# Order of blocks and work, mask-row loads, load queue and sum transfers in a fused attention and FP4 feed-forward kernel

### What does this kernel compute?

```python
def _attention_mc(x, Wq, Wk, Wv, Wo):
    q = _rope((x @ Wq.T) by heads)
    k = _rope((x @ Wk.T) by heads)
    v = (x @ Wv.T) by heads
    scores = jnp.einsum('bhqd,bhkd->bhqk', q, k) * scale
    scores = jnp.where(causal, scores, jnp.finfo(scores.dtype).min)
    attn = jax.nn.softmax(scores, axis=-1)
    out = jnp.einsum('bhqk,bhkd->bhqd', attn, v)
    return out.transpose(0, 2, 1, 3).reshape(B, S, D) @ Wo.T

def fp4_quant_dequant(x):          # blocks of 16 along the last dim
    scale = jnp.max(jnp.abs(xb), axis=-1, keepdims=True) / 6.0
    scale = jnp.maximum(scale, jnp.float32(1e-12))
    xn = xb / scale
    idx = jnp.searchsorted(_MID, jnp.abs(xn))
    return (_GRID[idx] * jnp.sign(xn) * scale).reshape(shape)

def fp4_linear(x, w):
    return jnp.einsum('bsk,nk->bsn', fp4_quant_dequant(x), fp4_quant_dequant(w))

xn = _layernorm(x)
h = silu(fp4_linear(xn, w_gate)) * fp4_linear(xn, w_up)
return x + _attention_mc(xn, Wq, Wk, Wv, Wo) + fp4_linear(h, w_down)
```

### What was edited?

The eight blocks go from (group, half) 00, 01, 10, 11, 21, 20, 31, 30 to 00, 10, 01, 11, 21, 20, 31, 30. All priorities, the pace shares and the lead of the maximum tiles have new values, and the two splitting steps (cast, rest) are costed and ranked anew, queries and keys apart. The mask rows of slots 0 and 1 are loaded once, right behind the input loads, under a semaphore of their own. The loads of groups 2 and 3 are issued by ScalarE and not by SyncE, and counted with 450 ns and a lag of 15 us in the scheduler. The softmax sums go straight from the accumulated tile to the compact one, without a trip through DRAM. The function load_slot is as before but takes the issuing engine, and waits for the stored mask rows no more.

```diff
@@ -111,7 +111,7 @@
 
 LN_PARTS = ((0,), (1,), tuple(range(2, GROUPS)))
 
-BLOCKS = ([(hg, qb) for hg in range(HGS - 2) for qb in range(QB)]
+BLOCKS = ([(hg, qb) for qb in range(QB) for hg in range(HGS - 2)]
           + [(hg, qb) for hg in range(HGS - 2, HGS) for qb in reversed(range(QB))])
 LAST = len(BLOCKS) - 1
 LAST_BLOCK_OF = [max(b for b, (_, block) in enumerate(BLOCKS) if block == qb) for qb in range(QB)]
@@ -125,16 +125,17 @@
 POOL_KINDS = ("h", "down", "x", "gate")
 
 
-FIRST = {("scale", "gate"): 0.171, ("scale", "x"): 0.375, ("scale", "down"): 2.929, ("scale", "h"): 4.203,
-         "mag": 2.053, "round": 0.452, "norm": 5.088, "weights": 0.513, "take": 0.206, "xq": 0.555, "gu": 0.419,
-         "silu": 0.042, "hid": 0.205, "h": 0.357, "down": 1.286, "add": 0.194, "tile": 0.615, "reduce": 0.255,
-         "score": 0.716, "x": 2.426, "kq": 1.65, "v": 3.776, "turn": 0.124, "exp": 0.718, "weigh": 0.954,
-         "proj": (1.161, 1.147)}
+FIRST = {("scale", "gate"): 2.823, ("scale", "x"): 0.02, ("scale", "down"): 2.858, ("scale", "h"): 2.22,
+         "mag": 2.607, "round": 3.836, "norm": 2.852, "weights": 0.92, "take": 0.753, "xq": 1.76, "gu": 0.026,
+         "silu": 1.043, "hid": 1.126, "h": 2.658, "down": 2.999, "add": 0.984, "tile": 1.711, "reduce": 1.101,
+         "score": 2.19, "load": 2.615, "x": 2.573, "kq": 0.02, "v": 6.453, "turn": 1.139, "exp": 1.172,
+         "weigh": 2.644, "proj": (2.846, 2.222), "mul": 1.134, "cast": 1.333, ("rest", "k"): 2.329,
+         ("rest", "q"): 9.31}
 WEIGHT = 250
 
-PACE = (0, 0.294, 0.765, 0.896)
-
-LEAD = 0.67
+PACE = (0, 0.56, 0.678, 0.785)
+
+LEAD = 0.673
 
@@ -144,8 +145,15 @@
 
 
 STACK = tuple((a, PARTS) for a in range(PARTS))
-LOADS = 2 * (len(STACK) + 1)
+LOADS = 2 * len(STACK)
 SLOTS = 3
+EARLY_EXTRAS = 2
+
+
+def loads_of(hg):
+
+    return LOADS + 2 * (EARLY_EXTRAS <= hg < SLOTS)
+
 
 ALL = "all"
 
@@ -248,14 +256,15 @@
                 deps = [(f"turn_{name}", g) if p == 0 else ("rest", name, g, 0)]
                 if p == 0 and g >= 2:
                     deps.append(("store", name, g - 2, PARTS - 1))
-                add(f"cast{p}", ("cast", name, g, p), "act", 2 * w * act_col + 100, *deps, first=0.6)
-                add(f"rest{p}", ("rest", name, g, p), "pool", 2 * w * pool_col + 100, ("cast", name, g, p), first=0.6)
+                add(f"cast{p}", ("cast", name, g, p), "act", 2 * w * 1.0 + 100, *deps, first=FIRST["cast"])
+                add(f"rest{p}", ("rest", name, g, p), "pool", 2 * w * 2.1 + 100, ("cast", name, g, p),
+                    first=FIRST["rest", name])
         for p in range(PARTS):
             for name in "kq":
                 made = ("cast", name, g, p) if p < PARTS - 1 else ("rest", name, g, PARTS - 2)
                 add(f"store{p}", ("store", name, g, p), "sp", 700.0, made, lag=2000.0)
         if g % 2:
-            for n in range(LOADS):
+            for n in range(loads_of(0)):
                 add("load", ("load", 0, g // 2, n), "sp", 700.0, ("store", "k", g, PARTS - 1),
                     ("store", "q", g, PARTS - 1), lag=5000.0, first=1.1)
 
@@ -277,7 +286,7 @@
         deps = [("h1", q[1] - 2)] if q[0] == "h" and q[1] >= 2 else []
         if q in ON_POOL:
             add("round", ("round", q), "dve", dve_ns(w, 2) + 150, ("mag", q), first=FIRST["round"])
-            add("mul", ("mul", q), "pool", w * pool_col + 100, ("round", q), *deps, first=0.5)
+            add("mul", ("mul", q), "pool", w * pool_col + 100, ("round", q), *deps, first=FIRST["mul"])
         else:
             add("round", ("round", q), "dve", dve_ns(w, 3) + 150, ("mag", q), *deps, first=FIRST["round"])
 
@@ -325,22 +334,23 @@
 
 
     for b, (hg, qb) in enumerate(BLOCKS):
-        if b == 0 or BLOCKS[b - 1][0] != hg:
+        if all(a != hg for a, _ in BLOCKS[:b]):
             if hg == 1:
                 deps = [("store", name, GROUPS - 1, p) for name in "kq" for p in range(PARTS)]
             elif hg == 2:
                 deps = [("gates", *GATE_JOBS[-1]), ("wd", WD_JOBS[-1])]
             elif hg:
                 deps = [[name for _, name in scores_at if BLOCKS[name[1]][0] == hg - SLOTS][-1]]
-            for n in range(LOADS if hg else 0):
-                add("load", ("load", hg, ALL, n), "sp", 700.0, *deps, lag=3500.0, first=1.5)
+            for n in range(loads_of(hg) if hg else 0):
+                add("load" if hg == 1 else "late_load", ("load", hg, ALL, n), "sp" if hg == 1 else "act", 450.0, *deps,
+                    lag=15000.0, first=FIRST["load"])
         for t in tiles_of(qb):
             j, keys_from, h, heads, keys, c = t
             diagonal = keys_from + keys == (j + 1) * PAIR
             behind = after_share(tiles_done / all_tiles - LEAD)
             tiles_done += heads * keys
             add("tile", ("tile", b, *t), "pe", heads * keys * pe_col + 10 + 60 * heads * diagonal,
-                ("load", hg, ALL if hg else qb, LOADS - 1), late, ("consts",), *behind, first=FIRST["tile"])
+                ("load", hg, ALL if hg else qb, loads_of(hg) - 1), late, ("consts",), *behind, first=FIRST["tile"])
             add("reduce", ("reduce", b, *t), "dve", heads * keys * dve_col + 65, ("tile", b, *t), first=FIRST["reduce"],
                 frees=("tile", b, *t))
         add("reduce", ("top", b), "dve", 450.0, first=0.2)
@@ -371,7 +381,7 @@
         deps = [("xq", g) for g in range(GROUPS)] if hg >= HGS // 2 else []
         add("take_acc", ("take_acc", b), "act", 500.0, streams["weigh"][-1], *deps, first=0.1)
         if b < LAST:
-            add("sums", ("sums", b), "sp", 2 * 700.0, ("take_acc", b), lag=4500.0)
+            add("sums", ("sums", b), "sp", 700.0, ("take_acc", b), lag=2500.0)
             add("recip", ("recip", b), "dve", 180.0, ("sums", b), first=2.0)
             add("spread", ("spread", b), "sp", 2 * 700.0, ("recip", b), lag=4500.0)
             add("scale_att", ("scale_att", b), "pool", 1300.0, ("spread", b))
@@ -464,7 +474,6 @@
     qscr = nc.dram_tensor("q_parts", [PARTS, 2, HALF, HEADS, OWN], BF16).ap()
     kxscr = nc.dram_tensor("k_extra", [ALL_ROWS - PRODUCTS, SEQ], BF16).ap()
     qxscr = nc.dram_tensor("q_extra", [PAIRS, OWN], BF16).ap()
-    sscr = nc.dram_tensor("sums", [len(BLOCKS), HG, GROUP], F32).ap()
     rscr = nc.dram_tensor("recips", [len(BLOCKS), HG, GROUP], F32).ap()
...
@@ -672,6 +681,57 @@
             return banks[:, SHARE * (n % SCORE_SLOTS):SHARE * (n % SCORE_SLOTS) + SHARE, :]
 
         acc = banks[:, SHARE * SCORE_SLOTS, :]
+
+        def extra_rows(hg, keys, cols):
+
+            slot = ks[hg] if keys else qs[hg]
+            dst = slot[PRODUCTS:ALL_ROWS if keys else MASK_ROWS, :, cols]
+            src = (kxscr if keys else qxscr)[:, cols]
+            return dst, src.unsqueeze(1).broadcast_to([src.shape[0], HG, src.shape[1]])
+
+        def load_slot(eng, hg, half, n):
+
+            heads = slice(hg * HG, (hg + 1) * HG)
+            if n == 0:
+                if hg == 0:
+                    for g in range(half * GROUPS // QB, (half + 1) * GROUPS // QB):
+                        eng.wait_ge(k_stored[g], PARTS * 16)
+                        eng.wait_ge(q_stored[g], PARTS * 16)
+                elif hg == 1:
+                    for g in range(GROUPS):
+                        eng.wait_ge(k_stored[g], PARTS * 16)
+                        eng.wait_ge(q_stored[g], PARTS * 16)
+                elif hg == 2:
+
+                    for g in range(GROUPS):
+                        eng.wait_ge(k_stored[g], PARTS * 16)
+                        eng.wait_ge(q_stored[g], PARTS * 16)
+                    for job in GATE_JOBS:
+                        wait_full(eng, ("gates", *job))
+                    for i in WD_JOBS:
+                        wait_full(eng, ("wd", i))
+                else:
+
+                    eng.wait_ge(score_full, 1 + max(last_score_of[b] for b in range(len(BLOCKS)) if BLOCKS[b][0] == hg - SLOTS))
+            keys = n % 2
+            slot, width = (ks[hg], SEQ) if keys else (qs[hg], OWN)
+            if half == ALL:
+                half = 0
+            else:
+                width //= QB
+            cols = slice(half * width, (half + 1) * width)
+            if n // 2 < len(STACK):
+                a, z = STACK[n // 2]
+                first = sum(z - a for a, z in STACK[:n // 2]) * HEAD
+                dst = slot[first:first + (z - a) * HEAD, :, cols]
+                if keys:
+                    src = kscr[a:z]
+                else:
+                    src = qscr[0:z - a]
+                src = src.rearrange("p f e h c -> (p f e) h c")[:, heads, cols]
+            else:
+                dst, src = extra_rows(hg, keys, cols)
+            eng.dma_start(dst, src).then_inc(loaded[hg][half], 16)
 
         @block.sync
         def _(sp):
@@ -699,6 +759,11 @@
             sp.dma_start(wd_raw, d["w_down"].rearrange("(r p) i -> p r i", p=P)).then_inc(down_loaded, 16)
```

(24 more changed lines are left out.)

### What did one profiled run look like?

One profiled execution on the slowest core, in us unless ns is written; L12 is line 12 of the kernel. 1 busy time (PEld: TensorE's weight loads), 2 busy tenths in 40 slices (PEclk: granted clock), 3 DMA queues, 4 the chain that ended last, 5 costly groups with the idle time before them and its releaser, 6 DMA issues. The chain is left out here.

```text
span 427.6 us, 6536 instructions; the slowest of 8 cores (421.0 to 427.6 us)
## 1 busy us (share of the span) xinstructions
PE 376.7 (88%) x2348; PEld 205.8 (48%) x2348; DVE 317.1 (74%) x585; ACT 227.4 (53%) x337; POOL 77.2 (18%) x84
## 2 busy tenths in 40 slices
PE   0698872988997998999969999999999999999997
PEld 0364661762342332456633334333445856676675
DVE  3689999559899999999578899988987640181154
ACT  2348542520550367677547675756475586766520
POOL 4037875000000021210320100211001030011010
PEclk9999995795698699999969999999999999999999
DMA  7966492892000000399610000000000000000011
GB/s 196 304 198 185 154 202 63 159 171 39 2 2 2 1 3 25 61 160 146 110 44 3 25 2 3 2 3 25 2 4 27 5 26 2 0 2 1 28 37 63
DMA packets 20430, 26.58 MB, mean 62 GB/s; under 512 B 4023, under 2 KB 16263, under 8 KB 19823
## 3 DMA queue, kind: packets, MB, share of 16 engines
q1 hardware_dynamic: 20191, 26.03, 26.8%
q0 software_dynamic: 64, 0.06, 0.2%
q10 hardware_dynamic: 144, 0.07, 0.1%
HBM read 20.23 MB, written 5.94 MB: 61 GB/s over the span
## 5 line engine op out<-in xcount | busy, mean ns | idle before, releaser
L1140 ACT ACTIVATE early<-banks 128x1024 f32<-128x1024 f32 (+3 forms) x192 | 146.1, 813 | 109.1 <-PE banks L962 107.9
L1375 DVE TENSOR_REDUCE top<-banks 128x1 f32<-128x512 f32 (+1 forms) x288 | 177.7, 682 | 20.0 <-PE banks L929 14.2
L929 PE MATMUL banks<-slot 104*128 104x512 bf16 (+1 forms) x240 | 83.3, 398 | 12.9 <-DVE top L1375 7.0
L962 PE MATMUL banks<-slot 107*128 107x512 bf16 (+3 forms) x288 | 74.7, 337 | 1.7 <-ACT early L1140 1.2
L978 PE MATMUL banks<-early,vs 128*32 128x512 f32 (+3 forms) x768 | 72.7, 497 | 0.6 <-ACT early L1140 0.6
L929 PEld LDWEIGHTS banks<-slot 104*128 104x128 bf16 x240 | 22.0, 101 | 58.2 <-issue 47.9
L962 PEld LDWEIGHTS banks<-slot 107*128 107x128 bf16 x288 | 26.4, 100 | 32.1 <-ACT early L1140 16.9
L895 PE MATMUL banks<-wguT,xqT 128*128 128x256 f32 (+1 forms) x192 | 39.3, 362 | 0.1
L895 PEld LDWEIGHTS banks<-wguT,xqT 128*128 128x128 f32 x192 | 34.6, 190 | 4.0 <-ACT xqT L1096 0.3
L978 PEld LDWEIGHTS banks<-early,vs 128*32 128x32 f32 x768 | 19.9, 110 | 32.7 <-issue 27.4
L965 PE MATMUL banks<-identb,futureb 128*128 128x128 bf16 x128 | 28.2, 223 | 0.0
(11 more groups left out here) (124 smaller groups left out, 447.9 us busy)
## 6 DMA issues: line engine op xcount, KB each, us to landing
slot<-k_parts SPq DMA_DIRECT2D x3, 768.0 KB
early<-recips SPq DMA_DIRECT2D x7, 256.0 KB
k_parts<-early SPq DMA_DIRECT2D x6, 256.0 KB, 3.3
k_parts<-hT SPq DMA_DIRECT2D x6, 256.0 KB, 4.4
slot<-k_parts SPq DMA_DIRECT2D x3, 512.0 KB
slot<-in_w_gu SPq DMA_DIRECT2D x1, 1408.0 KB, 12.8
slot<-k_parts SPq DMA_DIRECT2D x5, 256.0 KB
x_own<-in_x_own SPq DMA_DIRECT2D x4, 256.0 KB, 7.8
```

The lines of the kernel that those rows point to most:

```text
L929: mm = nc.tensor.matmul(bank[:, h * keys:(h + 1) * keys], qs[s][0:MASK_ROWS, h0 + h, j * P:(j + 1) * P], ks[s][0:MASK_ROWS, h0 + h, first: ...
L962: mm = nc.tensor.matmul(bank[:, side, 0:width], ks[s][0:ALL_ROWS, h, k0:k0 + P], qs[s][0:ALL_ROWS, h, q0:q0 + width], start=True, stop=True)
L1140: nc.scalar.activation(prob[:, n % PROB_SLOTS, :, 0:width], score_slot(n)[:, :, 0:width], ACT.Exp, scale=HEAD ** -0.5).then_inc(probs_read ...
L1375: nc.vector.tensor_reduce(top[:, j % QT, h0:h0 + heads, c:c + 1], job_bank(job)[:, 0:heads * keys].rearrange("p (h c) -> p h c", h=heads), ...
```

### How long did it take before?

| | value |
|---|---|
| time, median of 3 runs | 429.56 us (428.59 to 430.27) |
| profiled execution: time, span | 429.41 us, 427.6 us |
| spans of the 8 cores | 421.0 to 427.6 us |
| mean granted clock of TensorE, by core | 0.943 to 0.956 |
| TensorE busy | 376.7 us, 88% |
| VectorE busy | 317.1 us, 74% |
| ScalarE busy | 227.4 us, 53% |
| GpSimd busy | 77.2 us, 18% |
| maximum-tile reductions (VectorE, line 1375) | 288, 682 ns on average |
| load of slot 1: keys, queries | 1,536 KB, 768 KB in six transfers |

### What was predicted before the run?

VectorE was taken to set the pace up to about 160 us and TensorE to be the limit behind 280 us. Terms of -3, -2, -3, -2, 0 and +3 sum to -7, from 429.56 to 422.5 us, range 412 to 434.

### What happened to the run time?

The kernel now needs 5.0% more time.

The change made the kernel slower: 454.11 us against 429.59 us, ratio 1.0498 (95% interval 1.0431 to 1.0565). In that comparison the changed kernel had in each run at least two cores at a mean granted clock near 0.90 or lower, and the kernel before, by its times and its profiled run, had none, so 454.11 us holds some 10 us of clock besides; side by side once more, with all cores of both at 0.93 or more but in one run of the kernel before, it was 442.84 us against 430.02 us, ratio 1.0315 (1.0285 to 1.0345).

The account below looks back on a forecast made before the run.

Parts of the forecast that it names:

- Sum of -7 us, 422.5 us, range 412 to 434: Whole kernel: all terms together take 7 us from 429.56 us; chance of faster 0.64, same 0.12, slower 0.24.
- three gains, 7 us together: Forecast savings: shorter wait ahead of the gate transposes -2, new pace values -3, new block order lifting TensorE's clock -2.
- Loads queued on ScalarE cost issue time, +3: On ScalarE: issuing loads costs issue time and one wait among exponentials, with slack except at full blocks; 3 us slower.
- The direct sums save a round trip seven times, off the path: 0: Softmax sums: going straight to the compact tile saves seven round trips, none on the path, so no time gained.
- Mask rows ahead, -3: First maximum tile: its 3.7 us wait for mask rows leaves the path when they load early; about 3 us saved.
- The wait ahead of the gate transposes shrinks, -2: Ahead of the gate weights' transposes: a new order fills perhaps a third of the 6.9 us with tiles; 2 us saved.
- New pace, -3: Feed-forward groups: new pace values move the second out of VectorE's full stretch and the last two from the end; -3 us.
- the new order of blocks, which lifts the clock, -2: Early blocks: two small ones ahead of two large let exponentials and scores begin earlier, lifting TensorE's clock a little; -2 us.
- The strongest way to slower: slot 1's load uncovered, 438 us: Second block: needs all of slot 1, 2.3 MB, some 18 us of transfers; half uncovered stalls TensorE and VectorE, about 438 us.

### Why was the prediction wrong, and what the time went to?

The main cause: most of the load of the last head group's slot (1.9 of 2.3 MB, issued by ScalarE) goes out from 1.6 us ahead of an 8 KB store of reciprocals on, and the store then lands after 15.2 us in place of 1.4, in the one block where the two meet. In GpSimd's new order the scaling that needs these reciprocals stands ahead of the multiplication of the first hidden tile, and VectorE waits for that product, which frees the scale buffer of its next quantising step, before it reduces anything more. So TensorE and VectorE stand for 13 us near 235 us. With the load put behind the spread reciprocals, the median span of the cores at the usual granted clock (0.93 or more) fell from 438.9 to 428.0 us; with GpSimd's two instructions exchanged and the load left alone, to 429.3. With the load moved and the mask rows back behind the rest of each load, the kernel took 430.98 us against 430.02 before.

The Trainium skill's "DMA: Bandwidth & Descriptors", section "Queues, rings and completion order", says that the queues of SyncE and ScalarE are rings on the same 16 DMA engines, and that a transfer's semaphore increment lands only after every earlier write from that DMA engine, across its queues. The trace shows more than a late signal: of the store on SyncE's queue, issued at 220.82 us behind the load on ScalarE's, the 64-byte packets themselves started only between 228.81 and 234.88 us, while the load's ran until 233.45 us, and the signal came at 236.05 us. So it was the bytes that waited, and the rule on the signal can account for the last 1.2 us at most.

Point by point:

- *Sum of -7 us, 422.5 us, range 412 to 434.* Wrong in sign: 454.11 us at first (against 429.59), and 442.84 us with all cores at the usual clock, against 430.02. Of the 20 us between 422.5 and 442.84, some 8 are the load (11 in place of 3), 4 to 5 the mask rows, and most of the rest three gains, 7 us together, that did not come.
- *Loads queued on ScalarE cost issue time, +3.* This is the step that failed. The price was looked for in ScalarE's own time, where nothing was lost (225.5 us busy against 227.4). It lay in the small store that the load overtakes, and in what GpSimd has behind it: some 11 us, by two kernels, both with the mask rows back, that differ in nothing but the place of the load (448.55 and 437.59 us).
- *The direct sums save a round trip seven times, off the path: 0.* The small transfers of sums and reciprocals were not off the path, in either kernel. In the kernel before one sums store landed after 19 us, VectorE stood 5.6 us for it and TensorE 4.9 us for VectorE; it cost no more than that because GpSimd multiplied its hidden tiles ahead of the scaling that waited, an order that the new priorities reversed. What the direct sums alone are worth was not measured.
- *Mask rows ahead, -3.* Wrong in sign: alone in the kernel before, they cost 2.5 us (432.57 against 430.02). The 3.7 us wait went, but their transfers held up the stores and angles behind them, and VectorE, the full engine there, waited 5.5 us. In the changed kernel as it is no such cost could be told apart (a median span of 438.9 us, and 438.7 with the mask rows back, at the usual clock); with the load out of the way it was some 1.4 us (428.0 against 426.5 and 426.7), measured on different occasions.
- *The wait ahead of the gate transposes shrinks, -2.* The wait went from 6.9 to 0.3 us, more than forecast. Nothing was won: TensorE's other work was put there (the value products, now with 11.7 us of waits of their own for ScalarE's copies), and VectorE was full before and after (9.73 and 9.76 of 10 us).
- *New pace, -3, and the new order of blocks, which lifts the clock, -2.* Neither gain is there. With the costs of the load and of the mask rows taken out, the rest of the change is worth +1 us (ratio 1.0029, 1.0009 to 1.0048); its parts were not measured one by one. The clock did rise where it was looked for: without these two costs TensorE was granted 0.89 from 105 to 130 us and 0.97 from 130 to 160 us, and 0.83 in both before. The first block's maxima are complete some 11 us sooner (88.6 us against 100.0), yet TensorE is busy 377.2 us in a span of 428.6, and before 376.7 in 427.6: the idle time of 51 us was moved about, not filled. TensorE idles 2.3 us less from 60 to 160 us and 2.1 us less from 160 to 245 us, where the stop behind the late sums is gone, but 3.3 us more ahead of 60 us and 1.4 us more behind 400 us. TensorE stays the limit behind 280 us (59.78 of 60 us from 340 to 400, 60.00 before), and in the stretch that VectorE fills nothing was taken out of VectorE (322.3 us busy against 317.1).
- *The strongest way to slower: slot 1's load uncovered, 438 us.* The size was near by luck, and the place wrong. No tile waited for slot 1. The load that hurt was the last one, which no tile waited for either; it hurt a bystander.

### What carries over to other kernels?

A bulk load that nobody waits for can still stop the kernel, by holding up a small transfer in another queue; before such a load is moved, look at which small transfers are issued in the following 10 to 15 us, and what stands behind their consumers on an in-order engine. A late landing cost 5 us in one order of work and 13 us in another, so when priorities are retuned, each long transfer wait in the old trace is a candidate, however little it costs there; and whether it is harmless is read from the waits of the engines behind it, VectorE's for the sums here, before it is put down as off the path. Where one engine was full, freeing a wait on another one was worth nothing here, and moving transfers ahead of that engine's inputs cost 2.5 us.

### What did the runs show of the hardware?

A store of 8 KB, issued behind 1.9 MB of a load in another queue, took 12.6 to 15.9 us from issue to landing over all cores of four profiled runs, some ten times its 1.4 us. Its packets themselves waited: in the trace of 442.4 us they started 8.0 to 14.1 us behind the issue, and in an undisturbed block 0.9 us. With the load in the same queue, two transfers of it ahead and four behind, the store took 2.7 to 3.7 us, and the 256 KB spread load issued 0.6 us ahead of the four was scaled from only 9.6 us later. Behind the loads of two head groups in its own queue, in the kernel before, an 8 KB store was waited for 16.8 to 19.7 us.

Mask rows sent ahead, each row broadcast over four heads (480 KB in four transfers), kept the DMA engines full (share 1.06) at 91 GB/s from 26 to 34 us, and a later issue on the same queue took 3.21 us in place of 0.36.

The mean granted clock of a core was mostly near one of two values, 0.93 to 0.97 or 0.89 to 0.91, and cores went to the low one in pairs (0 and 1, 2 and 3, and so on), not by dies. In four runs all four cores of one die were lower still, at 0.80 to 0.88, and the kernel took 454.8 to 474.5 us. The value near 0.90 cost either kernel much the same: the median span rose from 425.6 to 432.7 us in the kernel before, and from 438.7 to 445.1 in the changed kernel with its mask rows back. Between 130 and 215 us a low core of the changed kernel was granted 0.73 to 0.81 where a core at 0.94 had 0.90 to 1.00. So a kernel's time, that of its slowest core, moved by 7 us (430.02 and 436.8, the kernel before) to 11 us (442.84 and 454.11, the changed one) between occasions without such pairs and with them, and two kernels are compared safely only by cores at the same clock.
